# A selective-scan and mixture-of-experts layer: conv taps as broadcast rows, a reordered start and fourth unit, and accumulating transfers for five batches

## The chip, the cores and the metric

The kernel runs on one core of a Trainium2 chip. The metric is the device time of one execution in microseconds (us).

## The reference

The input is 8 batches of 1024 tokens with 128 features each. The layer is a Mamba-like block with a residual and a layer norm, and then a top-2-of-8 mixture of experts with a residual and a layer norm:

```
def _L0_attn_ref(u, ...):
    x = u @ Win + b_in
    x = _depthwise_conv3_same(x, convw, convb)      # 3 taps along the tokens
    x = silu(x)
    # selective scan, 16 states per feature:
    dt = softplus(x @ Wdt + bdt); Bm = x @ Wb + bb; Cm = x @ Wc + bc
    #   h = exp(dt * A) * h + dt * Bm * x ;  y = sum over the 16 states of h * Cm
    z = silu(u @ Wg + bg)
    return x_ssm * z @ Wout + bout
def _L0_ffn_ref(x, Wg, W1, W2, W3):
    # gate logits, top 2 of 8 experts, softmax over the two
    # expert e: (silu(x @ W1[e].T) * (x @ W2[e].T)) @ W3[e].T, hidden size 341
    # the two experts' outputs are added with their gates
x = layernorm(x + attn(x));  x = layernorm(x + ffn(x))
```

## The kernel before

The work has four stages, each one a list of instructions per engine, written out in full and ordered by semaphores alone. Every engine takes its own list in order, so an instruction that waits holds up all that stands behind it on that engine.

**The start.** Weights and the first batch are loaded by SP's and ACT's queues. TensorE (PE) transposes the first batch. The conv is folded into the input projection: `win_tap[:, k, :]` is `Win` with its columns multiplied by tap k. For that VectorE (DVE) makes three diagonal matrices of the taps (`tap_diag`), PE multiplies them by ones (`make_taps`), and DVE multiplies the result by `win`. Then come, for batch 0, the projection to x (`project_x`), the silu on ScalarE (ACT), the projections to z, dt and B/C, all through the PSUM tile `ps_s`, and the softplus of dt in pieces (`abs_dt`, `relu_dt`, `exp_dt`, `ln_dt` on ACT, `sum_dt` and `mul_dtx` on DVE). `evacuate_bc` and `round_bc` bring B and C out of PSUM and round them, and `low_bc` takes their low part. ACT's `exp`/`ln` and its `silu` need different tables, and a change of table is an instruction of its own.

**The scan.** It has 8 batches of 16 units, one unit n per state (`rows(body)`). In unit n PE spreads row n of B over the partitions (`broadcast_b`, L744, into `ps_b[n % 2]`), DVE multiplies it by dt*x (`drive_of`, L1272) and runs the recurrence over 1024 tokens (`scan`, L1281), ACT makes the decay for a unit ahead (`decay_of`, L996), GpSimd (POOL) multiplies the state by C (L598), and PE adds the product of four units earlier into `ps_y` (`add_state`, L723). Between these the next batch is projected and the earlier one finished. In unit 0 the next batch is transposed (`transpose_u`, `evacuate_u`), in units 1 to 3 it is projected to x, and in unit 4 it gets its silu and its z: PE's list has in unit 4 the broadcast of unit 4, `add_state(b, 0)`, `project_z(b + 1)`, and then the broadcast of unit 5. `add_state(b, 0)` overwrites `ps_y` and so waits until ACT has copied the batch before out of it (`evacuate_y`, L1087). ACT's list has in unit 4 `silu_x(b + 1)`, `evacuate_y(b - 1)`, `silu_z(b + 1)`. In batches 0 and 1 ACT and POOL also take apart the expert weights into a high and a low part, one piece per unit (`LOWS`, `LOW_AT`, `stage_low` L1047, L606).

**The experts.** Tokens have been scattered by expert into `x_sorted`. 144 slots of 128 rows follow (`all_slots`), 88 for batches 0 to 4 and 56 for batches 5 to 7. A slot is a transpose, the two hidden projections, silu, product, transpose, and the output projection; DVE's last step of a slot is `evacuate_y(s)` (L1559), and POOL computes the target rows (`row_of`, L626) and scatters the 128 rows (`scatter_y`, L633) to `y_rows` in DRAM, which holds two rows for each token. `X_RING` = 8 input and `Y_RING` = 8 output buffers let POOL fall behind DVE. From slot 95 on, one batch in eight slots is mixed: SP loads both rows of all tokens (`load_y`, 1 MB, into `y_two`), POOL adds the two (`pair`, L639) and adds the sum to the layer's residual `x1` (`add_rows`, L644), and for batches 0 to 2 DVE takes the statistics of the second layer norm five slots after the load (`mix_stats_of`, L1564, which waits on `mix_added`), then a root in small steps (`ROOTS`), and the rows are normalised in the slots too. For batch 3 only the two additions are made there, for batch 4 only the load.

**The tail.** After the last slot DVE takes the statistics of batch 3, and then for batches 4 to 7 pairs (L1615), adds (L1620) and takes statistics, 5.7 us for each; ACT normalises and SP stores.

## Time and profile before

| | |
|---|---|
| median of 3 runs | 945.21 us (944.78 to 952.2) |
| profiled execution | 947.98 us, its span 946.1 us |
| start, to the first scan | 0 to 42.3 us |
| scan, 128 units | 42.3 to about 590 us |
| experts, 144 slots | about 590 to 912.6 us |
| tail | 912.6 to 946.1 us |

The span runs from the first instruction to the end of the last; the profiled execution's own time is 1.9 us longer, and 2.8 us longer than the median. Busy time of an engine is the time in which one of its instructions was executing.

### The profile page before, as it was taken

The page shows a single profiled execution, that of the slowest core. Times are in us where ns is not written, and L with a number is a line of the kernel's source. Part 1 is how long each engine was busy: PE and PEld are TensorE (multiplying, and loading weights), DVE is VectorE, ACT ScalarE, POOL GpSimd, SP SyncE. Part 2 cuts the span into 40 slices and gives each one's busy share as a digit, 9 for nine tenths or more (in the row PEclk, how much of TensorE's full clock was granted, in tenths as well). Part 3 has the DMA queues.
Part 4 walks back from the last instruction along what each step waited for, and adds up shares of the span by engine and source line. Part 5 has one row for each costly group of instructions (what it writes and reads, how often), then busy time and mean ns, then how long its engine had stood idle before and what let it go on. Part 6 is the DMA issues. An engine that isn't in the chain of part 4 may idle for free.

```text
span 946.1 us, 15423 instructions
## 1 busy us (share of the span) xinstructions
PE 780.2 (82%) x4275; PEld 604.6 (64%) x4275; DVE 809.4 (86%) x1342; ACT 528.5 (56%) x1148; POOL 686.7 (73%) x596
## 2 busy tenths in 40 slices
PE   5587887977987987978879578999998999999950
PEld 2244445655555556546537457999998999998940
DVE  1399979889999999899899996799698777889877
ACT  2566459349367475665574266555554555545745
POOL 3069877556789888888888587688888887898630
PEclk9677787697786895995985565999999999999975
DMA  1375435435456455456457383222327423433345
GB/s 36 130 305 159 156 114 160 150 131 177 144 159 189 156 169 176 151 154 189 149 158 251 124 260 98 66 77 80 95 78 225 124 80 111 153 106 105 82 142 169
DMA packets 97393, 135.73 MB, mean 143 GB/s; under 512 B 11472, under 2 KB 73568, under 8 KB 96480
## 3 DMA queue, kind: packets, MB, share of 16 engines
q1 hardware_dynamic: 85584, 112.49, 38.0%
q0 software_dynamic: 8704, 17.97, 5.6%
q10 hardware_dynamic: 3024, 4.29, 1.5%
q8 instruction: 38, 0.62, 0.3%
q14 instruction: 43, 0.35, 0.1%
HBM read 106.72 MB, written 28.00 MB: 142 GB/s over the span
## 4 chain that ended last, share of the span: by engine, by line
PE 41%; ACT 16%; POOL 14%; DVE 13%; issue 12%; DMA 3%; POOLq 0%; DVEq 0%; ACTq 0%
PE ps_y L723 7%; POOL prod L598 6%; PE ps_b L744 4%; PE ps_s L675 4%; PE ps_b L855 4%; DVE state L1281 3%; ACT decay L996 3%; PE ps_s L893 3%; PE ps_s L688 3%; PE ps_b L857 3%; PE ps_b L883 3%; PE ps_b L856 3%; POOL y_rows L633 3%; PE ps_s L895 2%; PE ps_s L756 2%
## 5 line engine op out<-in xcount | busy, mean ns | idle before, releaser
L598 POOL TENSOR_TENSOR prod<-state,c_all 128x1024 f32<-128x1024 f32 x128 | 315.1, 2462 | 139.7 <-DVE state L1281 129.9
L1281 DVE TENSOR_TENSOR_SCAN state<-decay,ps_b 128x1024 f32<-128x1024 f32 x128 | 292.3, 2283 | 3.1
L723 PE MATMUL ps_y<-ident,prod 128*128 128x128 f32 x1024 | 175.7, 327 | 13.6 <-ACT yz L1087 13.6
L723 PEld LDWEIGHTS ps_y<-ident,prod 128*128 128x128 f32 x1024 | 139.7, 168 | 70.7 <-issue 63.6
L633 POOL DMA_INDIRECT y_rows<-y_slot,y_row x144 | 150.0, 1041 | 45.9 <-DVE y_slot L1559 28.0
L1272 DVE TENSOR_TENSOR ps_b<-dtx,ps_b 128x1024 f32<-128x1024 f32 x128 | 156.1, 1220 | 31.0 <-PE ps_b L744 30.2
L996 ACT ACTIVATE decay<-dt,a_dn 128x1024 f32<-128x1024 f32 x128 | 142.3, 1141 | 31.7 <-DVE state L1281 30.4
L744 PE MATMUL ps_b<-bc_split,pick 64*128 64x512 f32 x256 | 115.1, 536 | 44.9 <-DVE state L1281 40.8
L576 POOL DMA_INDIRECT x_sorted<-x_row,place x128 | 130.8, 1022 | 29.2 <-issue 27.8
L1182 ACT ACTIVATE act<-ps_b 128x341 f32<-128x341 f32 x144 | 65.7, 456 | 145.6 <-PE ps_b L857 144.4
L855 PE MATMUL ps_b<-w_hi,x_hi 128*128 x288 | 112.1, 389 | 10.3 <-DVE x_lo L1543 9.6
L744 PEld LDWEIGHTS ps_b<-bc_split,pick 64*128 64x128 f32 x256 | 47.4, 231 | 103.8 <-DVE state L1281 60.4
L857 PE MATMUL ps_b<-w_hi,x_lo 128*128 x288 | 92.0, 319 | 0.0
L856 PE MATMUL ps_b<-raw,x_hi 128*128 x288 | 91.8, 319 | 0.0
L1543 DVE TENSOR_TENSOR x_lo<-ps_s,x_hi 128x128 fp32r<-128x128 f32 x144 | 41.8, 290 | 52.1 <-ACT x_hi L1178 50.1
L1548 DVE SCALAR_TENSOR_TENSOR hid<-act,x_slot,ps_b 128x341 f32<-128x341 f32 x144 | 82.2, 571 | 2.9 <-PE ps_b L857 2.0
L1553 DVE TENSOR_TENSOR hid_lo<-ps_b,hid_hi 128x384 fp32r<-128x384 f32 x144 | 79.3, 551 | 0.4 <-ACT hid_hi L1186 0.4
L893 PE MATMUL ps_s<-w,hid_hi 128*128 x432 | 75.1, 282 | 1.2 <-DVE y_slot L1559 1.2
L1186 ACT CAST hid_hi<-ps_b 128x384 fp32r<-128x384 f32 x144 | 70.0, 486 | 1.3 <-PE ps_b L883 1.3
L883 PE MATMUL ps_b<-ident,hid 128*128 128x128 f32 x432 | 70.6, 272 | 0.1
L893 PEld LDWEIGHTS ps_s<-w,hid_hi 128*128 128x128 f32 x432 | 66.6, 189 | 1.7 <-issue 1.5
L895 PE MATMUL ps_s<-w,hid_lo 128*128 x432 | 64.4, 258 | 0.0
(204 smaller groups left out, 1309.9 us busy)
## 6 DMA issues: line engine op xcount, KB each, us to landing
c_all<-c_rows SPq DMA_DIRECT2D x128, 512.0 KB, 3.8
x_slot<-x_sorted SPq DMA_DIRECT2D x144, 65.0 KB
y_two<-y_rows SPq DMA_DIRECT2D x8, 1024.0 KB, 5.9
u_in<-in_L_attn_u_dram SPq DMA_DIRECT2D x8, 512.0 KB, 7.3
u_res<-in_L_attn_u_dram SPq DMA_DIRECT2D x8, 512.0 KB, 5.9
x_rows<-x_row SPq DMA_DIRECT2D x8, 512.0 KB, 3.8
out_dram<-x SPq DMA_DIRECT2D x8, 512.0 KB
raw<-in_L_ffn_W_dram SPq DMA_DIRECT2D x2, 1365.0 KB, 11.2
```

Source lines behind the costliest of these rows:

```text
L576: nc.gpsimd.indirect_dma_start(x_sorted[:, :], bass.IndirectOffsetOnAxis(place[b % ROWS][:, k, j:j + 1], 0), x1_row[b % ROWS][:, j, :], No ...
L598: nc.gpsimd.tensor_tensor(prod[:, n % RING, :], state[:, n % RING, :], c_all[:, n % C_RING, :], ALU.mult).then_inc(prod_ready, 1)
L633: nc.gpsimd.indirect_dma_start(y_rows[:, :], bass.IndirectOffsetOnAxis(y_row[:, s % ROW_RING:s % ROW_RING + 1], 0), y_slot[:, i, :], None) ...
L723: ins = nc.tensor.matmul(ps_y[:, j * P:(j + 1) * P], prod[:, n % RING, j * P:(j + 1) * P], ident[:], is_transpose=True, start=n == 0 and j ...
L744: ins = nc.tensor.matmul(ps_b[n % 2][:, s], pick[:, n, :], bc_split[par][:, s], start=True, stop=True)
L855: nc.tensor.matmul(dst, a_hi, b_hi, start=start, stop=False)
L856: nc.tensor.matmul(dst, a_hi, b_lo, start=False, stop=False)
L857: return nc.tensor.matmul(dst, a_lo, b_hi, start=False, stop=stop)
L893: nc.tensor.matmul(ps_yo, hid_hi[:, p, c * P:(c + 1) * P], chunk(c, True), start=c == 0, stop=c == HC - 1)
L996: nc.scalar.activation(decay[:, n % RING, :], dt[par][:], ACT.Exp, scale=a_dn[:, n:n + 1]).then_inc(decay_ready, 1)
L1272: nc.vector.tensor_tensor(ps_b[n % 2][:], dtx[par][:], ps_b[n % 2][:], ALU.mult).then_inc(drive_ready, 1)
L1281: nc.vector.tensor_tensor_scan(state[:, n % RING, :], decay[:, n % RING, :], ps_b[n % 2][:], 0.0, ALU.mult, ALU.add).then_inc(state_ready, 1)
```

## The change

1. Taps: the host hands over the conv weights twice, by feature and by tap. `tap_rows` is loaded as three rows, each broadcast to 128 partitions, and one DVE instruction of 128x384 makes `win_tap`. The diagonals, PE's product and the three small multiplications go. `Win` and the taps are loaded first on ACT's queue, the other first loads stay on SP's.
2. The start: ACT loads the silu table before anything else, rounds the bias `bout` ahead of the silu, and loads the exp/ln table right behind the silu. B/C are projected first, into `ps_b[1]`, then dt; batch 0's z is projected into `ps_y` only in unit 0, behind the broadcasts of units 0 and 1, and its silu is taken in unit 4. The relu of batch 0 is on DVE. Batch 1's input is loaded at the start.
3. Unit 4: `evacuate_y` goes ahead of `silu_x` on ACT; `project_z` is split, its first half in unit 4, its second behind the broadcast of unit 5.
4. The low parts: 18 pieces of up to 456 or 512 columns, in units 5 to 8, 14 and 15 of batch 0 and 1, 2, 5, 7, 14 and 15 of batches 1 and 2, staged in `x1_row[2]` alone.
5. Mixing: for batches 0 to 4 `load_y`, `pair` and `add_rows` are replaced by two POOL transfers of 512 KB that add into `x1` as they land (`add_choice`), the second 4 slots after the first and behind its landing; the statistics are 8 slots after the first (slot 93 + 8b). Batch 4 is mixed so too, with its transfers at slots 125 and 129. `y_two` holds batches 5 to 7. In the tail DVE takes the statistics of batches 3 and 4, and pairs and adds for 5 to 7.

```diff
-        first_loads = [(win[:], Win), (b_in_c[:], col(b_in)), (wg[:], Wg), (bg_c[:], col(bg)), (cw[:], convw), (cb[:], col(convb))]
+        tap_loads = [(win[:], Win), (tap_rows, convw[1:2, :].broadcast_to([P, taps * P]))]
+        first_loads = [(b_in_c[:], col(b_in)), (cw[:], convw[0:1, :].rearrange("o (p k) -> (o p) k", k=taps)), (cb[:], col(convb)),
+                       (bg_c[:], col(bg)), (wg[:], Wg)]
...
-            return slots[0] + 7 + 8 * b
-        PAIR_AT, ADD_AT, STATS_AT = 1, 3, 5
+            return slots[0] + 5 + 8 * b
+        SECOND_AT, STATS_AT = 4, 8
...
+        PIECE = 456
+        LOWS = [(k, c, min(w, n - c)) for k, w, n in ((0, PIECE, EH), (1, PIECE, EH), (2, HALF, E * HP)) for c in range(0, n, w)]
+        LOW_AT = [(0, n) for n in (5, 6, 7, 8, 14, 15)] + [(b, n) for b in (1, 2) for n in (1, 2, 5, 7, 14, 15)]
...
+        def bc_bank(b):
+            return ps_s if b else ps_b[1]
...
 (SP)
+            sp.wait_ge(ut_in, 1)
+            sp.dma_start(u_in[:], u_v[1]).then_inc(u_loaded, 16)
...
 (POOL)
+            def add_choice(b, k):
+                if k == 0:
+                    last = first_slot[group_of[b]] + slots[group_of[b]]
+                    for r in range(Y_RING):
+                        wait(pool, y_saved[r], 16 * (-(-(last - r) // Y_RING)))
+                    wait(pool, x1_loaded, 16)
+                else:
+                    wait(pool, y_first[b], 16)
+                nc.gpsimd.dma_start(x1_of(b), y_v[b][:, :, k, :], accum_op=ALU.add).then_inc((y_first, y_second)[k][b], 16)
...
                 for b in range(MIXED):
-                    if s == MIX_AT(b) + PAIR_AT:
-                        pair(b)
-                    if s == MIX_AT(b) + ADD_AT:
-                        add_rows(b)
+                    if s == MIX_AT(b):
+                        add_choice(b, 0)
+                    if s == MIX_AT(b) + SECOND_AT:
+                        add_choice(b, 1)
...
 (PE, start)
-            make_taps()
-            pe.wait_ge(tap_ready, taps)
+            pe.wait_ge(tap_ready, 1)
             project_x(0)
-            project_z(0)
             pe.wait_ge(w_loaded, WEIGHTS)
+            project_bc(0)
             nc.tensor.transpose(ps_y[:, 0:E], wgate[:], ident[0:E, 0:E]).then_inc(wgate_in, 1)
             project_dt(0)
-            project_bc(0)
             pe.wait_ge(pick_ready, 1)
-            pe.wait_ge(wgate_ready, 1)
...
 (PE, units)
-                    broadcast_b(b, par, n)
+                    if not (first and n == 1):
+                        broadcast_b(b, par, n)
+                    if first and n == 0:
+                        broadcast_b(b, par, 1)
+                        project_first_z()
+                    if not last and n == 5:
+                        project_z(b + 1, 1)
...
                         if n == 4:
-                            project_z(b + 1)
+                            project_z(b + 1, 0)
...
 (ACT, start)
-            act.preload_act_table_set(EXP_LN)
+            act.preload_act_table(ACT.Silu)
+            for dst, src in tap_loads:
+                act.dma_start(dst, src).then_inc(taps_loaded, 16)
...
+            act.wait_ge(w_loaded, WEIGHTS)
+            nc.scalar.copy(ones_r[:], ones[0:2 * TWO, :])
+            nc.scalar.copy(bout_r[:], bout_v).then_inc(bout_hi, 1)
             silu_x(0)
-            silu_z(0)
-            act.wait_ge(w_loaded, WEIGHTS)
+            act.preload_act_table_set(EXP_LN)
+            evacuate_bc(0)
+            round_bc(0, 0)
             act.wait_ge(wgate_in, 1)
             nc.scalar.copy(wgate_t[:], ps_y[:, 0:E]).then_inc(wgate_ready, 1)
-            nc.scalar.copy(ones_r[:], ones[0:2 * TWO, :])
-            nc.scalar.copy(bout_r[:], bout_v).then_inc(bout_hi, 1)
             abs_dt(0)
-            relu_dt(0)
-            evacuate_bc(0)
-            round_bc(0, 0)
             exp_dt(0)
...
 (ACT, units)
                         if n == 4:
+                            if first:
+                                silu_z(0)
+                            else:
+                                evacuate_y(b - 1)
                             silu_x(b + 1)
-                            if not first:
-                                evacuate_y(b - 1)
                             silu_z(b + 1)
...
 (DVE)
+            def first_relu():
+                wait(dve, dtabs_ready, 1)
+                nc.vector.tensor_scalar(dt_relu[:], ps_s[:], bdt_c[:], 0.0, ALU.add, ALU.max).then_inc(dtrelu_ready, 1)
...
+            dve.wait_ge(taps_loaded, 16 * len(tap_loads))
+            nc.vector.tensor_tensor(win_tap[:], tap_rows.rearrange("p (k m) -> p k m", k=taps),
+                                    win[:].unsqueeze(1).broadcast_to([P, taps, P]), ALU.mult).then_inc(tap_ready, 1)
...
             def mix_stats_of(b, j):
-                wait(dve, mix_added, b + 1)
+                if b < MIXED:
+                    wait(dve, y_second[b], 16)
+                else:
+                    wait(dve, mix_added, b - MIXED + 1)
```

## Rows read from the trace of the kernel before

**Rows 1.** The page: busy us (share of the span) xinstructions.

```profile
PE 780.2 (82%) x4275; PEld 604.6 (64%) x4275; DVE 809.4 (86%) x1342; ACT 528.5 (56%) x1148; POOL 686.7 (73%) x596
```

**Rows 2.** Timeline, the start: start us, us, engine line op, [idle before, releaser].

```profile
4.22 4.14 POOL L543 TENSOR_SCALAR_AFFINE_SELECT prod<-prod 64x2048 f32<-64x2048 f32 x2
...
7.36 1.01 ACT L940 COPY u_pad<-ps_s 128x1024 f32<-128x1024 f32 x1 [5.28 <-PE ps_s L669]
...
11.38 8.08 PE L688 MATMUL ps_s<-u_pad,win_tap 128*128 128x512 f32 x12 [0.78 <-DVE win_tap L1453]
...
19.62 1.28 ACT L948 ACT_TABLE_LOAD   x1 [11.25 <-PE ps_s L688]
...
22.38 2.62 PE L675 MATMUL ps_s<-u_pad,wg 128*128 128x512 f32 x4 [2.92 <-ACT xs L950]
...
26.30 3.75 PE L675 MATMUL ps_s<-xs,wdt 128*128 128x512 f32 x4 [1.09 <-ACT z L955]
...
32.35 1.90 PE L675 MATMUL ps_s<-xs,wbc 128*64 128x512 f32 x4 [2.30 <-ACT dt_relu L966]
...
36.38 1.05 ACT L970 ACTIVATE dt_abs<-dt_abs 128x1024 f32<-128x1024 f32 x1
...
42.34 2.29 DVE L1281 TENSOR_TENSOR_SCAN state<-decay,ps_b 128x1024 f32<-128x1024 f32 x1
```

**Rows 3.** The waits: us in total, times, longest us.

```profile
DVE ps_b L1272 <- PE ps_b L744: 30.2, 20, 5.1
```

**Rows 4.** Timeline, unit 1 of batch 0: DVE's drive.

```profile
46.71 1.23 DVE L1272 TENSOR_TENSOR ps_b<-dtx,ps_b 128x1024 f32<-128x1024 f32 x1 [2.08 <-PE ps_b L744]
```

**Rows 5.** Timeline, units 4 and 5 of batches 1, 4 (three middle rows) and 6.

```profile
126.54 1.23 DVE L1272 TENSOR_TENSOR ps_b<-dtx,ps_b 128x1024 f32<-128x1024 f32 x1 [5.15 <-PE ps_b L744]
...
324.81 1.02 ACT L1087 COPY yz<-ps_y 128x1024 f32<-128x1024 f32 x1
...
326.87 1.88 PE L675 MATMUL ps_s<-u_pad,wg 128*128 128x512 f32 x4
...
329.46 1.23 DVE L1272 TENSOR_TENSOR ps_b<-dtx,ps_b 128x1024 f32<-128x1024 f32 x1 [1.02 <-PE ps_b L744]
...
464.30 1.23 DVE L1272 TENSOR_TENSOR ps_b<-dtx,ps_b 128x1024 f32<-128x1024 f32 x1 [2.63 <-PE ps_b L744]
```

**Rows 6.** Timeline, slots 97 to 99, while batch 0 is mixed.

```profile
812.12 0.41 DVE L1559 TENSOR_REDUCE y_slot<-ps_s 128x128 f32<-128x256 f32 x1
...
814.18 0.41 DVE L1559 TENSOR_REDUCE y_slot<-ps_s 128x128 f32<-128x256 f32 x1
...
815.60 0.29 DVE L1564 BATCH_NORM_STATS2 stats<-x 128x6 f32<-128x128 f32 x1 [1.01 <-POOL x L644]
...
816.95 0.41 DVE L1559 TENSOR_REDUCE y_slot<-ps_s 128x128 f32<-128x256 f32 x1
```

**Rows 7.** Timeline, slots 121 and 122, POOL's last addition and DVE.

```profile
865.25 2.38 POOL L644 TENSOR_TENSOR x<-x,y_two 128x1024 f32<-128x1024 f32 x1
...
865.51 0.42 DVE L1559 TENSOR_REDUCE y_slot<-ps_s 128x128 f32<-128x256 f32 x1
...
866.11 1.57 DVE L1593 SCALAR_TENSOR_TENSOR mix_off<-mix_moments,mix_rs 128x16 f32<-128x16 f32 x1
...
868.74 0.41 DVE L1559 TENSOR_REDUCE y_slot<-ps_s 128x128 f32<-128x256 f32 x1
```

**Rows 8.** The page: POOL's scatters of slots, busy us, mean ns of one.

```profile
L633 POOL DMA_INDIRECT y_rows<-y_slot,y_row x144 | 150.0, 1041 | 45.9 <-DVE y_slot L1559 28.0
```

**Rows 9.** POOL's scatters of tokens (L576, 65 KB each): time to landing.

```profile
DMA to landing us min/median/max: 2.3/3.8/7.6
```

**Rows 10.** The tail, tile y_two: time to landing of its three loads.

```profile
DMA to landing us min/median/max: 5.4/7.8/10.1
```

**Rows 11.** Timeline, the tail: SP's loads, and DVE's pair for batch 5.

```profile
915.82 2.64 SPq L494 DMA_DIRECT2D y_two<-y_rows  x3
...
922.29 1.22 DVE L1615 TENSOR_TENSOR y_two<-y_two 128x1024 f32<-128x1024 f32 x1
```

More of the change, by code:

```diff
@@ L157, in build @@
         y_t = yz
-        tap_diag = prod[:, 2, 0:taps * P].rearrange("p (k m) -> p k m", k=taps)
+        tap_rows = prod[:, 2, 0:taps * P]
         bout_v = state[0:2 * TWO, RING - 1, 0:HALF]
@@ L275, in build @@
         x1_loaded = sem("x1_loaded")
[L276 removed]
+        y_first = [sem(f"y_first{i}") for i in range(B - LATE_Y)]
+        y_second = [sem(f"y_second{i}") for i in range(B - LATE_Y)]
+        y_loaded = {b: sem(f"y_loaded{b}") for b in range(B - LATE_Y, B)}
         mix_paired, mix_added = sem("mix_paired"), sem("mix_added")
@@ L441, in body @@
                     load_c(b, par, n)
-                    if n == 0 and not last:
+                    if n == 0 and not first and not last:
                         wait(sp, ut_in, b + 1)
@@ L486, in group_sorted @@
                             sp.wait_ge(sent, scattered_before(b, NT))
-            def load_y(b):
-                if b >= Y_BATCHES:
-                    sp.wait_ge(mix_added, b - Y_BATCHES + 1)
-                last = first_slot[group_of[b]] + slots[group_of[b]]
-                for r in range(Y_RING):
-                    wait(sp, y_saved[r], 16 * (-(-(last - r) // Y_RING)))
-                sp.dma_start(y_of(b), y_v[b]).then_inc(y_loaded[b], 16)
             def store(b):
@@ L512, in _ @@
                 load_slot(s, s % X_RING)
-                for b in range(MIXED + 1):
-                    if s == MIX_AT(b):
-                        load_y(b)
-                    if b < EARLY and s == NORMAL_AT[b] + NT + 5:
+                for b in range(EARLY):
+                    if s == NORMAL_AT[b] + NT + 5:
                         store(b)
@@ L520, in _ @@
                 store(b)
-            for b in range(MIXED + 1, B):
-                load_y(b)
+            for b in range(MIXED, B):
+                for r in range(Y_RING):
+                    wait(sp, y_saved[r], 16 * (-(-(S - r) // Y_RING)))
+                sp.dma_start(y_of(b), y_v[b]).then_inc(y_loaded[b], 16)
             for b in range(EARLY, B):
@@ L677, in project @@
                     ins.then_inc(done, 1)
-            def make_taps():
-                wait(pe, diag_ready, taps)
-                nc.tensor.matmul(ps_b[0][:, 0:taps * P], ones[:], tap_diag.rearrange("p k m -> p (k m)"),
-                                 start=True, stop=True).then_inc(tap_in, 1)
             def project_x(b, pieces=range(2 * taps)):
@@ L954, in silu_z @@
                 wait(act, yz_ready, b - ROWS + 1)
-                nc.scalar.activation(z[b % ROWS][:], ps_s[:], ACT.Silu, bias=bg_c[:]).then_inc(z_ready, 1)
-                act.preload_act_table_set(EXP_LN)
+                nc.scalar.activation(z[b % ROWS][:], (ps_s if b else ps_y)[:], ACT.Silu, bias=bg_c[:]).then_inc(z_ready, 1)
+                if b:
+                    act.preload_act_table_set(EXP_LN)
             def abs_dt(b):
@@ L1232, in _ @@
             act.preload_act_table_set(EXP_LN)
+            for b in range(EARLY, MIXED):
+                mix_deviation(b)
             for b in range(EARLY, B):
-                mix_deviation(b)
+                if b >= MIXED:
+                    mix_deviation(b)
                 for j in range(NT if b < B - 1 else NT // 2):
@@ L1653, in mix_moments_of @@
                     mix_piece(b, i)
-            mix_moments_of(EARLY)
+            for b in range(EARLY, MIXED):
+                mix_moments_of(b)
+            for b in range(EARLY, MIXED):
+                mix_offset(b)
             for b in range(MIXED, B):
-                pair(b)
-                if b != MIXED + 1:
+                dve.wait_ge(y_loaded[b], 16)
+                y = y_of(b)
+                nc.vector.tensor_tensor(y[:, :, 1, :], y[:, :, 1, :], y[:, :, 0, :], ALU.add).then_inc(mix_paired, 1)
+                if b > MIXED:
                     mix_offset(b - 1)
-                add_rows(b)
+                dve.wait_ge(mix_paired, b - MIXED + 1)
+                nc.vector.tensor_tensor(x1_of(b), x1_of(b), y[:, :, 1, :], ALU.add).then_inc(mix_added, 1)
                 mix_moments_of(b)
-                if b == MIXED:
-                    mix_offset(b)
             mix_offset(B - 1)
```

70 lines of the change are left out of this document (30 added, 40 removed).

## The prediction

> **What bounds the kernel now.** I read the page first. DVE is busy for 86% of the span, PE for 82% [rows 1]. The stages have different limits, so I went through the timeline stage by stage. In the scan DVE sets the pace: a unit is a drive of 1.23 us and a recurrence of 2.29 us [rows 2, 5], 3.5 us together, and whatever else DVE must do or wait for is added to it. The waits view gives what it waits for: nearly all of it is PE's broadcast of B, 30.2 us in 20 places [rows 3]. In the start no engine is busy for long. It is one chain, and every link on it counts in full: to the first scan at 42.34 [rows 2]. In the slots PE, ACT and DVE hand one tile round a ring of 2.06 to 2.07 us (812.12 to 814.18 [rows 6]), and POOL has room beside it. In the tail DVE works nearly without a gap. So the change touches four places in which the path runs, and each is costed by itself, against the profiled execution of 947.98 us. That one lies 2.8 us over the median of 945.21; the sum is taken off the median for the forecast.
>
> **The start.** Taps: in the kernel before, the first product for x starts at 11.38, while the transposed batch is in SBUF at 7.36 + 1.01 = 8.37 [rows 2]. The diagonals, PE's product and two of three multiplications leave the chain. What is left is one DVE multiplication with two SBUF inputs; a third of a 1.23 us instruction (1024 columns [rows 5]) and a fixed part makes some 0.5 us. It may have to wait for POOL: its two selects over `prod` hold from 4.22 to 8.36 [rows 2], and in the slots a small DVE instruction with SBUF inputs took 1.57 us beside POOL's addition [rows 7]. So the product starts between 8.4 and 8.9; I take 8.9 and have 2.5 us.
>
> The silu table, 1.28 us [rows 2], is loaded at 0.8 while nothing is there to do: 1.3 us. z leaves the chain: dt starts at 26.30 in place of 22.38 [rows 2], 3.9 us. Between the end of dt (26.30 + 3.75 = 30.05) and the exp at 36.38 lie 6.3 us: abs, relu, B/C's projection, its copy and its rounding [rows 2]. Only abs stays, 1.1 us, as PE stood for 2.30 us for it and the relu together: 5.2 us less. The relu on DVE runs beside ACT's exp and ln, of 1.05 us each [rows 2]; it costs nothing while it is shorter than those two. B/C's projection, 1.9 us, and the gate's transpose, 0.3, now stand ahead of dt: 2.2 us back. The table for exp, 1.28, runs beside B/C's projection of 1.9. Sum: 2.5 + 1.3 + 3.9 + 5.2 - 2.2 = 10.7 us.
>
> Its bounds: x's twelve products took 8.08 us, and dt's four 3.75 against z's four in 2.62 [rows 2], so PE's speed changes on the way. If x and B/C all ran at dt's pace of 0.94 a product, that would be 11.3 in place of 8.08 and 3.75 in place of 1.90: 5.1 us more, and 5.6 left. With dt at z's pace (1.1 less), and the product at 8.4, it is 12.3. I keep 6 to 12.3.
>
> **Units 1 and 2 of batch 0.** DVE waits 2.08 us and 1.10 us there [rows 4] because the broadcasts stand behind a transpose that waits for a late input, and a projection. The broadcast of unit 1 now goes first, and the input is loaded 30 us ahead. Behind it come z's four products and the transpose. z lies where PE has the 3.5 us of a unit; the broadcast of unit 2 is due only at the end of the scan of unit 1. I count both waits as gone, 3.2 us, with 2 as the lower bound, since z's four products may take 2.62 or 3.75 [rows 2].
>
> **Unit 4.** Eight waits of DVE on the broadcast are touched, from the first at 46.71 [rows 4] to the last at 464.30 [rows 5]: the two above, and one behind unit 4 in each of batches 1 to 6: 5.15, 2.84, 0.99, 1.02, 2.57 and 2.63 us, 15.2 in all. The rows of batch 4 show how it comes about: ACT copies `ps_y` at 324.81, behind the silu of x; then PE can add the state, then it projects all of z from 326.87 for 1.88 us, and only then comes the broadcast, so the drive starts at 329.46, 1.02 late [rows 5]. With the copy first it ends before the silu does, since the last state of the batch before is added in unit 3, ahead of the last products of x that the silu waits for. The added state then lies beside the silu (1 us), and half of z, 0.94, goes behind the broadcast (1 more). So the broadcast is 1.9 us earlier and the wait of 1.02 is gone. Where PE is at the pace of dt's 3.75 [rows 2], twice the 1.88, both parts double: 3.8 earlier in a chain that was up to 5.15 late. The table for the silu now comes behind the copy, which may make the silu up to 1.28 us later. I leave 2.2 us of the 15.2 standing: 13 us, between 7 (only the halved z counts) and 15.2. What is late next is the gate of the batch before in unit 6: it waits for PE's transposes behind ACT's silu of z. That silu is earlier than before by about 1 us, since z's second half ends earlier; if it were not, DVE would wait there for what the silu is late.
>
> **The low parts.** POOL's and ACT's work is nearly the same, 18 pieces for 16. Moved into batch 2, and into units 14 and 15, they stand beside DVE's small routing steps, which read SBUF twice. Nothing above counts a gain from it. The cost is zero if POOL ends a piece within the unit; a collision is priced by [rows 7], where a small instruction took 1.57 us and its slot was 1.2 longer: 1.2 lost for each. Six pieces lie in batch 2: 0 to 7 us. I take 0, and keep 3 for the range.
>
> **The slots.** The five slots in which POOL's additions hold the ring are 0.70, 0.67, 0.70, 1.36 and 1.16 us longer than 2.07: the first runs from 814.18 to 816.95 [rows 6], the last from 865.51 to 868.74 [rows 7]. In the first three DVE waits for `add_rows` (1.01 us [rows 6]); in the other two a DVE instruction is held while POOL reads SBUF [rows 7]. Together 4.6 us, which go with the additions. In their place POOL has ten transfers, and DVE waits for the landing of the second in batches 0 to 2. No row shows such a transfer. Its issue on POOL: a scatter of 128 rows takes 1.04 us [rows 8]; these have 1024 rows, so the cost lies between 1 and, if it grew with the rows, 8.3 us. POOL stands idle for 45.9 us ahead of its 144 scatters [rows 8], 0.3 us a slot with all its other work in; in slots without tokens' scatters I estimate 0.5, 4 us in eight slots. It may fall behind by eight slots, 16.5 us, less a landing of up to 7.6 [rows 9]: some 9 us. Two transfers at 2.4 us each, what POOL's addition took [rows 7], fit. I take 2.4; the issue is then hidden.
>
> Landing: a scatter of 65 KB lands 3.8 us after its issue (2.3 to 7.6) [rows 9], a load of 1024 KB in 5.4 us when it is the first of three [rows 10]. An adding transfer of 512 KB must read its target too. Bounds: 3.8 and, with both ends together and the issue, 3.8 + 5.4 + 2.4 = 11.6. I take 7.5, near the load of the same number of bytes read. The wait is due four slots after the issue, 8.3 us, less 1.4 because POOL issues behind its scatter of that slot: 6.9. So DVE waits 0.6 us in each of three batches, 1.8 in all. The slots give 4.6 - 1.8 = 2.8 us; with landings at 11.6 they would give 4.6 - 14.1 = -9.5.
>
> The Trainium skill, "DMA: Bandwidth & Descriptors", section "Anatomy of one DMA", puts a transfer from GpSimd at about 2.0 us and its bytes at 436 GB/s. For 512 KB that is an estimate of 3.2 us, below the lower bound; by it no wait would be left and the sum would be 1.8 us more.
>
> **The tail.** DVE takes the statistics of batch 4 where it paired and added before, so two instructions of 1.22 go. But the loads for batch 5 start at 915.82 as before [rows 11], and the first lands 5.4 us later [rows 10], at 921.2; the pair started at 922.29 [rows 11]. So of 2.4 us only 1.1 can come: 1.0.
>
> **Sum:** 10.7 + 3.2 + 13 + 2.8 + 1.0 = 30.7 us; 947.98 gives 917.3, the median 945.21 gives 914.5.
>
> **The rivals.** (a) The transfers land late: 11.6 us. All else holds, the sum is 10.7 + 3.2 + 13 - 9.5 + 1.0 = 18.4, time 926.8. For it: the source is read in rows of 512 bytes, and every byte of the target is read and written. Against: twice as many bytes of plain load come in 5.4 us [rows 10]. 15%.
>
> (b) The other side, slower than before. Issuing 1024 rows costs POOL 8.3 us. Two of them are 16.6 us where eight slots leave POOL 4: 12.6 us over, in five batches 63, less the 9 of slack: 54 us lost, against 32.5 from the other places with the additions gone: 966.7. It decides from where the loss passes 32.5, at about 6.2 us for each issue. For it: POOL's cost may well be per row. Against: nothing in the trace, as 128 rows cannot be split into a fixed part and a part per row. 6%.
>
> (c) Unit 4 gives little: PE stays at the slower of its two paces there and the silu is later by the table. Then only the halved z counts, 7 us in place of 13: 920.5. For it: four of the six waits are over 2.5 us, more than the products cost at the faster pace. 15%.
>
> (d) The low parts collide with DVE's routing in batch 2, and the start gives 7: 30.7 - 3 - 3.7 = 24: 921.2. 14%.
>
> (e) The change does not do what it says in the start: the taps' rows or `Win`, now on ACT's queue, land after 8.9, or the start's weights hold up the silu, which now waits for all of them; the start then gives no more than 5: 920.2. 5%.
>
> **How the numbers follow.** The forecast, 914.5, has 45%. Its own bounds go from 905 (12.3 + 3.2 + 15.2 + 4.6 + 1.1 = 36.4 gives 908.8, and 3 us for other waits on PE, of the 30.2 [rows 3]) to 922. With (c), (d) and (e), which end at 920 to 921, and most of (a), at 927, the range of 906 to 928 leaves out (b) and some of the ends. Faster by over 1% (below 935.8; 1% is about what a measurement of this kernel can tell from no change) has 90%, within 1% 4%, for two of the misfortunes together or an issue of 5 to 6 us; slower by over 1% 6%, which is (b).
>
> **What would show it.** The first scan near 31.6; no wait of DVE over 0.3 in units 1 and 2; after unit 4 waits of DVE below 1 us in batches 1 to 6; the copy of `ps_y` ahead of the silu. POOL's transfers: their length, near 2.4, and their landing, near 7.5; the idle time ahead of DVE's L1564 in the first slot of statistics; no slot of 3 us. Batch 5's pair 8.6 us after the last slot's end. Wrong would make it: transfers of over 6 us on POOL, a wait of 4 us or more at each of the three statistics, or new waits of DVE in batch 2.

## The result

| | before | after |
|---|---|---|
| median of 4 runs each, us | 947.13 | 915.58 |
| profiled execution / span, us | 947.98 / 946.1 | 907.56 / 905.8 |
| first scan starts | 42.34 | 28.19 |
| `y_slot` first to last (144 slots) | 595.20 to 912.15 | 562.73 to 873.83 |

The ratio is 0.957 (95% interval 0.9529 to 0.9611); it rests on the runs of 907.56 and 908.44 us and leaves out the other two, 922.72 and 924.46 us, taken for disturbed. But a repeat of the same kernel (f4) took 923.7 to 926.1 us in all six runs, at a ratio of 0.9741: the longer form is the kernel's own, and what sets it apart is the main finding below. The forecast was 914.5, within 906 to 928; the profiled execution, by the same sum, was to be 917.3.

Between the two profiled executions 40.3 us went: 14.2 in the start, 18.3 between first scan and first slot, 5.8 in the slots and 2.0 behind the last slot. The forecast was 10.7, 16.2, 2.8 and 1.0, 30.7 in all.

**The start.** Timeline of after: start us, us, engine line op, [idle before, releaser]. These answer to [rows 2].

```profile
5.96 0.67 DVE L1471 TENSOR_TENSOR win_tap<-prod,win 128x384 f32<-128x384 f32 x1 [5.96 <-DMA prod<-in_L_attn_convw_dram]
7.39 1.01 ACT L954 COPY u_pad<-ps_s 128x1024 f32<-128x1024 f32 x1 [5.31 <-PE ps_s L673]
8.54 6.85 PE L687 MATMUL ps_s<-u_pad,win_tap 128*128 128x512 f32 x12 [1.20 <-POOL prod L546]
...
16.99 1.90 PE L679 MATMUL ps_b<-xs,wbc 128*64 128x512 f32 x4 [1.60 <-ACT xs L964]
18.98 1.98 PE L679 MATMUL ps_s<-xs,wdt 128*128 128x512 f32 x4
...
22.22 1.06 ACT L984 ACTIVATE dt_abs<-dt_abs 128x1024 f32<-128x1024 f32 x1
22.40 1.28 DVE L1278 TENSOR_SCALAR dt_relu<-ps_s,bdt_c 128x1024 f32<-128x1024 f32 x1
...
28.19 2.29 DVE L1305 TENSOR_TENSOR_SCAN state<-decay,ps_b 128x1024 f32<-128x1024 f32 x1
```

x starts at 8.54, where 8.9 was taken. It takes 6.85 us for 8.08, and dt 1.98 for 3.75. TensorE's granted clock is in the windows view (PEclk, 1.00 is 2.4 GHz, 0.50 is 1.2, ahead of the last two columns). Here it is before, for x and for dt, and then after, for the same two:

```profile
11.40:19.40 8.00, 8.00 (x12) 3.17 (x12) 1.05 (x1) 0.00 (x0) 0.00 (x0) 1.00 0.00 0
26.30:30.00 3.70, 3.70 (x4) 1.14 (x4) 0.68 (x1) 2.03 (x4) 0.00 (x0) 0.50 0.00 0
```

```profile
8.60:15.30 6.70, 6.70 (x12) 2.73 (x12) 1.82 (x2) 0.82 (x2) 2.64 (x15) 1.00 0.28 77
19.00:20.90 1.90, 1.90 (x5) 0.66 (x4) 0.00 (x0) 1.87 (x2) 0.00 (x0) 1.00 0.01 2
```

dt's gain goes with the clock, 0.50 before and 1.00 after; it is 1.96 to 1.98 in each of the 13 profiled executions with the new taps. x's does not: the granted clock is 1.00 in both, and in the same 13 executions x takes anything from 6.78 to 8.11 us. Why is open, and x's 1.2 us belong to this execution.

**The waits of the scan.** The same line of the waits view as [rows 3], and then unit 4 of batch 4 against [rows 5].

```profile
DVE ps_b L1296 <- PE ps_b L752: 9.3, 8, 2.5
```

```profile
294.29 1.01 ACT L1101 COPY yz<-ps_y 128x1024 f32<-128x1024 f32 x1 [0.66 <-PE ps_y L731]
...
296.77 1.09 PE L731 MATMUL ps_y<-ident,prod 128*128 128x128 f32 x8
...
298.08 1.12 PE L679 MATMUL ps_s<-u_pad,wg 128*128 128x512 f32 x2 [0.22 <-ACT xs L964]
...
299.67 1.22 DVE L1296 TENSOR_TENSOR ps_b<-dtx,ps_b 128x1024 f32<-128x1024 f32 x1
```

30.2 us of waits in 20 places have become 9.3 in 8. The copy of `ps_y` ends at 295.30, before the state is to be added at 296.77, and the drive at 299.67 waits for nothing. All eight touched waits are gone. So are some 5 us in units that the sum didn't name: unit 8 of batches 1, 5 and 6 is 1.0, 0.6 and 0.9 us shorter from scan to scan, and units 0 and 1 of batch 2 together 2.0.

**What got worse.** Batch 3 took 70.77 us (from scan to scan, 215.8 to 286.6), 4.75 more than before, while batch 4 took 64.64, 1.26 less. Both are in the windows view. Rows 1 to 3 are batch 3, rows 4 to 6 batch 4.

```profile
215.80:247.00 31.20, 25.77 (x124) 15.40 (x124) 31.06 (x30) 16.57 (x24) 29.18 (x18) 0.99 0.45 152
247.00:257.30 10.30, 10.30 (x26) 5.22 (x25) 9.65 (x9) 7.58 (x27) 7.77 (x6) 0.50 0.64 170
257.30:286.60 29.30, 23.12 (x107) 17.61 (x106) 26.78 (x28) 18.40 (x35) 20.97 (x12) 0.71 0.50 158
286.60:317.80 31.20, 24.82 (x119) 14.60 (x118) 31.05 (x30) 15.74 (x25) 27.97 (x17) 1.00 0.43 153
317.80:328.10 10.30, 9.16 (x44) 4.84 (x42) 10.21 (x10) 10.24 (x28) 8.16 (x6) 1.00 0.63 192
328.10:351.20 23.10, 17.57 (x75) 13.96 (x75) 22.43 (x25) 14.08 (x31) 19.79 (x11) 0.59 0.62 191
```

In batch 3 the clock was at 1.2 GHz from 247.0 to 257.3, in batch 4, at the same distance from the batch's first scan, at 2.4. What follows from it, in the timeline of batch 3:

```profile
246.13 2.95 PE L679 MATMUL ps_s<-xs,wdt 128*128 128x512 f32 x4 [2.32 <-DVE x_row L1322]
...
255.11 2.98 PE L679 MATMUL ps_s<-xs,wbc 128*64 128x512 f32 x4
...
258.78 1.23 DVE L1296 TENSOR_TENSOR ps_b<-dtx,ps_b 128x1024 f32<-128x1024 f32 x1 [1.24 <-PE ps_b L752]
...
263.41 1.41 DVE L1344 TENSOR_TENSOR off<-less_mean,rstd 128x8 f32<-128x8 f32 x1 [1.08 <-ACT rstd L1043]
...
273.10 2.36 POOL L601 TENSOR_TENSOR prod<-state,c_all 128x1024 f32<-128x1024 f32 x1
273.15 3.38 DVE L1289 TENSOR_TENSOR bc_split<-bc_val,bc_split 32x1024 fp32r<-32x1024 f32 x1
```

and the same steps in batch 4:

```profile
316.71 1.98 PE L679 MATMUL ps_s<-xs,wdt 128*128 128x512 f32 x4 [2.32 <-DVE x_row L1322]
...
322.57 1.90 PE L679 MATMUL ps_s<-xs,wbc 128*64 128x512 f32 x4 [0.51 <-ACT dt_relu L980]
...
330.84 0.20 DVE L1344 TENSOR_TENSOR off<-less_mean,rstd 128x8 f32<-128x8 f32 x1
...
339.37 1.22 DVE L1289 TENSOR_TENSOR bc_split<-bc_val,bc_split 32x1024 fp32r<-32x1024 f32 x1
```

The two projections are 1 us longer each. DVE waits 1.24 us for a broadcast behind the second. ACT waits 3.51 us for the same projection and is late with `rstd`: DVE waits 1.08 for it, and its tiny step takes 1.41 for 0.20. And GpSimd, which in batch 4 is a scatter behind (its product starts at 340.24, 0.87 behind DVE's low part), is now on time: its product starts at 273.10, 0.05 ahead of DVE's low part of B and C, which takes 3.38 us in place of 1.22 and ends 1.07 behind the product. Unit by unit batch 3 is 0.7, 1.3, 2.4 and 2.2 us longer than batch 4 in units 8, 10, 11 and 13, and 0.6 shorter in unit 14.

**The slots.** Around batch 0's second transfer: GpSimd's timeline, then DVE's first statistics ([rows 6]), then the page's line.

```profile
776.62 1.73 POOL L648 DMA_DIRECT2D x<-y_rows  x1
777.65 1.04 POOL L629 TENSOR_SCALAR y_row<-x_slot,dump 128x1 uint32<-128x1 f32 x1
...
779.99 0.33 POOL L629 TENSOR_SCALAR y_row<-x_slot,dump 128x1 uint32<-128x1 f32 x1
```

```profile
783.15 0.41 DVE L1581 TENSOR_REDUCE y_slot<-ps_s 128x128 f32<-128x256 f32 x1
783.48 0.28 DVE L1589 BATCH_NORM_STATS2 stats<-x 128x6 f32<-128x128 f32 x1
```

```profile
x<-y_rows POOLq DMA_DIRECT2D x10, 512.0 KB, 6.6
```

A transfer costs GpSimd 1.73 us, lands after 6.6, at 783.2, and DVE's statistics at 783.48 wait for nothing. The slots of 2.7 to 3.4 us are gone: from slot 89 on none takes over 2.3.

### The profile page after: what moved, and what is told of

It is laid out like the page before. It is cut to its first block, busy times and chain, and to the rows that moved or that the text cites. A ratio compares the mean times of both kernels' runs of the same rounds, so it can differ in the third digit from the quotient of the medians.

```text
span 905.8 us, 15401 instructions
## 1 busy us (share of the span) xinstructions
PE 758.9 (84%) x4273; PEld 596.0 (66%) x4273; DVE 807.3 (89%) x1336; ACT 526.4 (58%) x1148; POOL 686.5 (76%) x600
## 4 chain that ended last, share of the span: by engine, by line
PE 39%; DVE 23%; issue 16%; ACT 13%; POOL 5%; DMA 3%; DVEq 0%; POOLq 0%; ACTq 0%; SPq 0%
DVE state L1305 9%; DVE ps_b L1296 8%; PE ps_b L869 5%; PE ps_s L907 4%; PE ps_b L897 4%; PE ps_b L871 4%; PE ps_y L731 4%; PE ps_b L870 4%; PE ps_s L909 3%; POOL y_rows L636 3%; ACT decay L1010 3%; PE ps_b L752 3%; ACT yz L1028 2%; PE ps_s L764 2%; ACT x_row L1051 2%
## 5 line engine op out<-in xcount | busy, mean ns | idle before, releaser
L636 POOL DMA_INDIRECT y_rows<-y_slot,y_row x144 | 147.7, 1026 | 43.5 <-DVE y_slot L1581 24.3
L752 PE MATMUL ps_b<-bc_split,pick 64*128 64x512 f32 x256 | 112.7, 526 | 47.6 <-DVE state L1305 45.7
```

What stands on the lines that cost most here:

```text
L636: nc.gpsimd.indirect_dma_start(y_rows[:, :], bass.IndirectOffsetOnAxis(y_row[:, s % ROW_RING:s % ROW_RING + 1], 0), y_slot[:, i, :], None) ...
L752: ins = nc.tensor.matmul(ps_b[n % 2][:, s], pick[:, n, :], bc_split[par][:, s], start=True, stop=True)
```

## The experiments

Each ran 5 or 6 times, beside 11 runs of the kernel before on the same chip; its median was 947.42, 947.43 and 950.81 us for the three groups of four, and the third group was on another chip than the first two. "Low level in units 7 to 9" is short for PEclk 0.50 in a stretch that begins some 30 us behind the batch's first scan (29 to 34 us, but for one of 25).

### The parts, taken back one at a time

**e1**

```
-MIXED = group_of.count(0)
+MIXED = group_of.count(0) - 1
-nc.gpsimd.dma_start(x1_of(b), y_v[b][:, :, k, :], accum_op=ALU.add)
+load_y(b) on SP; pair(b) and add_rows(b) on GpSimd, as before
```

> The changed kernel with its mixing undone: loads of both rows by SP, additions on POOL, batch 4 in the tail, as before. Theory (the parts add up as the two traces show): the five long slots come back (4.6 us of excess over 2.07) with what else the slots lost (5.8 us in all), and the tail is 1.9 us longer, so 7.7 us over the changed kernel, 915.3 against 907.6; the waits of DVE on POOL's addition are again 1 us in batches 0 to 2. Rival (the slots are shorter for another reason, the moved weights' pieces or PE's clock): only the tail's 1.9 us come back, 909.5, with the additions hidden in the slots.

915.77 us profiled, ratio 0.9726 (0.9684 to 0.9768), median 920.4 of 915.8 to 930.6. Slots 317.2 us for 311.1 and 1.7 more behind them, with batch 3 as in after (70.80). The transfers are worth some 8 us: the theory's size, over twice the 3.8 forecast.

**e2**

```
-if not last and n == 5: project_z(b + 1, 1)
-if n == 4: project_z(b + 1, 0)
+if n == 4: project_z(b + 1)
 ACT, unit 4: silu_x(b + 1) ahead of evacuate_y(b - 1) again
```

> The changed kernel with unit 4 as before: the silu of x ahead of the copy of ps_y, and all of z projected in unit 4. Theory (the order in unit 4 is what the waits were): DVE again waits for the broadcast behind unit 4 in batches 1 to 6, 15.2 us in all, 0.5 to 1 us less if batch 1 now has no low part beside it: 922 against 907.6. Rival (the large waits of 5.15, 2.84, 2.57 and 2.63 us were PE's lower clock at that point, which other parts of the change moved): each wait is about 1 us, as it was in batches 3 and 4, 6 us in all, 913.6.

917.84 us (916.3 to 921.0), ratio 0.9702 (0.9676 to 0.9727), between the two. Its profile has the waits behind unit 4 back, 11.3 us in six batches (11.8 in scan-to-scan distances), and in units 7 to 9 only three short stretches at the low level (3.4 us each, in batches 3, 5 and 6, as the kernel before has them; unit 8 is 0.6 to 0.9 longer there and nothing follows). So against the profiled execution of after it lost 11.8 and gained batch 3's 5 to 6: I had not known of the second.

**e4**

```
-LOW_AT = [(0, n) for n in (5, 6, 7, 8, 14, 15)] + [(b, n) for b in (1, 2) for n in (1, 2, 5, 7, 14, 15)]
+LOW_AT = [(0, n) for n in range(5, 11)] + [(1, n) for n in range(11)]     # and 16 pieces of EH // 5
```

> The changed kernel with the weights' low parts in the 16 pieces and the places of before (units 5 to 10 of batch 0, 0 to 10 of batch 1). Theory (their place does nothing for the path, as POOL is late for nobody): within 1 us of the changed kernel, 907.6. Rival (POOL and ACT fall behind when a piece stands in every unit of batch 1): 2 to 4 us more, 911, with waits of DVE in batches 0 and 1, such as the 0.91 us at unit 8 of batch 1 of the kernel before, and the recurrences of batch 1 waiting for decays.

910.35 us profiled, ratio 0.9669 (0.9617 to 0.972); three runs at 910 to 913 and three at 923 to 926. Its batch 3 is without the loss (64.81), and still the time isn't below after's: in unit 11 of batch 0 `sum_dt` took 4.32 us, held by two instructions of GpSimd in a row, so that the unit is 7.69 for 4.58, and that of batch 1 7.06 for 4.65.

```profile
68.78 1.35 POOL L608 TENSOR_TENSOR raw<-raw,x_row 128x546 fp32r<-128x546 f32 x1
69.22 4.32 DVE L1273 TENSOR_TENSOR dt<-dt_relu,dt_abs 128x1024 f32<-128x1024 f32 x1
```

The new places save these 5.5 us. Against that stands unit 14 of batch 1, 4.70 here for 6.06, for a reason that is open, so that batches 0 to 2 together are 4.7 us longer than in after. The rival's 911 was met, but by a collision and not by waits for GpSimd or for the decays.

**e5**

```
+if n == 13 and not last:
+    wait(pool, bclo_ready, b + 2)      # GpSimd's product behind DVE's low part
```

> The changed kernel, and POOL's product of unit 13 waits until DVE has taken the low part of B and C of the next batch. In the changed kernel that DVE instruction took 3.38 us in place of 1.22 in batches 2 and 3, where POOL's product started 0.08 us behind the recurrence and DVE's instruction 0.15 behind it. Theory (whoever reads SBUF first holds the other for its whole instruction): both take 1.22 us, 4.3 us gained, 903.3; POOL's product of unit 13 starts 1.3 us later in batches 0 to 3, in a unit that is 4.8 us long, and nobody waits for it. Rival (POOL is late from then on and PE and the ring of four states wait for it): the gain is lost again in units 14 and 15, 907.6 or more.

919.48 us (917.7 to 920.8), ratio 0.9709 (0.9684 to 0.9733). The gain didn't come. The gate worked: unit 13 of batches 2 and 3 took 5.12 for 7.29 and 7.30, and the low part 1.22 each time. But four batches, 3 to 6, now had the low level in units 7 to 9, 68.4 to 69.9 us each for 64.6. Here is batch 4 of it from its first scan on:

```profile
286.20:317.50 31.30, 26.95 (x132) 16.48 (x131) 31.13 (x31) 17.10 (x27) 27.91 (x17) 0.99 0.45 152
317.50:327.80 10.30, 10.30 (x26) 4.88 (x24) 9.57 (x9) 7.23 (x24) 8.01 (x6) 0.50 0.62 182
```

So the spread of the runs and this loss had one candidate: how many batches meet the low level in units 7 to 9 for 10 us or more. The fall at 247.0 in batch 3 follows a gap of 2.32 us, in which TensorE waited for DVE's `x_row`; but batches 2 and 4 to 6 have the same gap and no fall. The next four kernels test it.

### The idle stretch filled

**f4**: the changed kernel, unchanged.

> The changed kernel once more, unchanged, for its own spread on this chip. If the lower clock level in units 7 to 9 is what sets apart its runs, they fall in a group near 908 us (one batch or none with it) and one near 922 us (batches 3 to 6 with it), with a difference of three to four times 4 us and a lower mean granted clock in the second. If they differ for some other reason, the times spread evenly, or the clock is the same in both.

923.82 us, all six from 923.68 to 926.12, ratio 0.9741 (0.971 to 0.9771). So the changed kernel was in its long form every time. The profile has the low level in units 7 to 9 in batches 2, 4 and 6, which take 72.34, 71.85 and 71.89 us, and not in 3 and 5 (64.80, 64.63); the expectation had it in all of 3 to 6. The two runs of 922.72 and 924.46 us of the first four have no profile; their times and clocks (0.848 and 0.844, here 0.841 to 0.849) fit this form. Rows 1 and 2 are batch 4, rows 3 and 4 batch 5:

```profile
287.90:317.20 29.30, 26.45 (x129) 16.26 (x127) 29.12 (x29) 15.87 (x18) 25.94 (x17) 0.97 0.45 147
317.20:330.90 13.70, 12.87 (x28) 6.06 (x28) 11.59 (x11) 8.58 (x31) 10.03 (x7) 0.50 0.63 174
359.70:389.00 29.30, 23.94 (x118) 14.20 (x116) 29.13 (x29) 15.03 (x17) 26.07 (x17) 1.00 0.43 148
389.00:402.70 13.70, 11.30 (x52) 6.27 (x52) 13.56 (x13) 12.80 (x41) 11.50 (x8) 0.99 0.73 207
```

**f1**

```
+def add_nothing(count):                     # zeros, added to ps_y
+    for _ in range(count):
+        nc.tensor.matmul(ps_y[0:64, 0:P], ident[0:64, 64:128], ident[0:64, 0:P], start=False, stop=False, ...)
 if n == 8:
     if not first:
+        add_nothing(8)
         wait(pe, res_ready, b)
```

> The changed kernel with eight TensorE matmuls of zero added into the accumulator of y (64x64 by 64x128) in unit 8 of batches 1 to 6, just ahead of the wait for the residual, where TensorE was idle for 2.32 us (L679 waits for x_row). The result is unchanged. Theory (TensorE's pace): batch 3 of the changed kernel took 70.77 us against 64.64 in batch 4 because the granted clock was at its lower level from 247.0 to 257.3 us, so that the projections of units 8 to 10 came late, and because VectorE's low part then met GpSimd's product (3.38 instead of 1.22 us). Every batch is open to this, and runs of 920 us are those in which batches 3 to 6 all have it. With the idle stretch filled, the clock stays up in units 8 to 10 of all batches, batches 3 to 6 take 64.6 us each, the profiled time is 901 to 904 us, and the runs lie within 4 us of each other. Rival (the clock's fall has another cause, or the late units do): batch 3, or batches 3 to 6, still take 68 to 71 us and the runs lie between 907 and 925 us as before, or later by the 0.3 us that the fillers delay the projection.

904.09 us: five runs from 903.20 to 904.32, one at 919.96 (clock 0.843 for 0.857); ratio 0.9527 (0.9493 to 0.9561), 19.7 us under f4 on the same chip. Batches 3 to 6 take 64.83, 64.59, 64.58 and 64.60. In batch 4 the filler takes most of the idle time, and the clock stays up (the windows row, units 7 to 9):

```profile
308.97 1.96 PE L757 MATMUL ps_y<-ident 64*64 64x128 f32 x16
...
311.35 1.12 PE L679 MATMUL ps_s<-xs,wdt 128*128 128x512 f32 x2 [0.42 <-DVE x_row L1328]
```

```profile
311.00:321.50 10.50, 9.55 (x42) 5.12 (x42) 10.40 (x10) 10.14 (x33) 8.63 (x6) 1.00 0.68 186
```

**g2**: the same filler in unit 2 instead.

```
-add_nothing(8) in unit 8
+if n == 2 and not first:
+    add_nothing(8)                          # behind project_x
```

> A control for the filler: the same eight matmuls of zero, but in unit 2 of batches 1 to 7, where TensorE isn't idle for long; the idle 2.32 us of unit 8 are left as they were. Theory (the idle stretch ahead of the projection of dt is what lets the clock fall): batches with the clock at the lower level in units 7 to 9 are found again, and the time is 907 to 926 us, most runs over 915. Rival (any small shift of the work breaks a pattern that repeats from batch to batch, wherever the added matmuls are): 902 to 906 us in all runs, as with the filler.

923.68 us (921.9 to 923.8), ratio 0.9721 (0.9694 to 0.9747). g1 below, with the filler in unit 8 and z whole, took 903.35 on the same chip. The low level in units 7 to 9 is back, in batches 2 and 6 for 10.2 us each and in 3 to 5 for 3 to 7. Some of its time is its own: in four batches the filler holds up a broadcast for 1.3 to 1.6 us, 5.7 in all. That is far from the 19 to 20 us between the two, and the low level is back in the trace: the place of the filler decides, not its presence, and the rival falls. That the added work comes in the idle stretch, and that the clock then stays up, is shown; that a fall takes an idle stretch of one exact shape isn't, as batches 2 and 4 to 6 of after have the same gap without one.

**f3**

```
+if n == 11 and not last: add_nothing(4)
+if n == 12 and not last: add_nothing(8)
```

> The filler of unit 8, and four such matmuls of zero in unit 11 and eight in unit 12 of batches 0 to 6, where TensorE is busy for 0.1 to 0.6 of a unit and the clock was at its lower level from there to the end of each batch. Theory: the clock stays up through units 12 to 15, the waits of 0.5 us in unit 14 of batches 4 to 6 and of 1.4 us in batch 1 go, and the time is 2 to 4 us below the filler of unit 8 alone. Rival: what bounds units 13 and 14 is VectorE's own work (the low part, gate, offset and residual), so that the filler gives nothing, or it costs 1 to 3 us where the transposes of unit 13 stand behind it.

903.67 us, all six from 902.30 to 906.26, ratio 0.9532 (0.9501 to 0.9564). The mean clock rose from 0.857 to 0.875, but not where it was meant to. Here is the low level behind unit 10 in batch 4, in f1 and then in f3:

```profile
322.85:346.80 23.95, 20.24 (x79) 16.18 (x79) 23.30 (x26) 13.96 (x31) 20.66 (x11) 0.50 0.59 184
```

```profile
330.00:347.00 17.00, 15.51 (x61) 12.90 (x62) 16.36 (x19) 7.05 (x12) 13.92 (x8) 0.50 0.63 198
```

The filler won some 7 us at 2.4 GHz in units 11 and 12, which take as long as in f1 (4.75 and 3.6 us), so there the higher clock is worth nothing. Behind them TensorE stands for 3.57 us, and from 330.0 on the clock is down as before. Unit 14 of batches 3 to 6 takes 5.43 to 5.45 us in both, with a wait of DVE for the broadcast of 0.46 to 0.48 us behind it in both. So f3 doesn't tell what a higher clock in units 13 to 15 would give, nor whether DVE's own work bounds them.

**f2**: e5's gate and f1's filler.

> The same filler, and GpSimd's product of unit 13 waits for VectorE's low part of B and C (the edit of the run before that gave no gain). Theory: that gate did what it should, since unit 13 of batches 2 and 3 fell from 7.28 and 7.30 to 5.12 us, but its run had the clock at the lower level in units 7 to 9 of all of batches 3 to 6, four times 3.75 us. With both, no batch has either loss: batch 2 takes 64.1 to 65.4 us, batches 3 to 6 about 64.6, and the profiled time is 899 to 902 us, 1 to 3 below the filler alone. Rival (the gate itself makes later units late, through GpSimd, which starts the next product late): 915 to 920 us again, or 2 to 10 above the filler alone.

904.23 us (903.4 to 911.9), ratio 0.9552 (0.9513 to 0.959). No long batches, so the rival's times are out; but no gain over f1 either: batch 2 is 1.5 us shorter (unit 13 takes 5.12), and batch 3 1.6 longer, for a broadcast that comes 1.43 late behind its unit 1. Why, I leave open; the same place in batch 4 of e4 waits 1.85 without the gate.

### The parts again, with the filler

**g1**: f1, and z whole in unit 4 again, with the copy still first.

```
-if not last and n == 5: project_z(b + 1, 1)
-if n == 4: project_z(b + 1, 0)
+if n == 4: project_z(b + 1)
```

> The changed kernel with the filler of unit 8, and both halves of z in unit 4 again, with ScalarE's copy of y still first there: one of the two halves of the edit to the fourth unit. With the whole edit undone the six batches 1 to 6 were 3.3, 1.3, 1.0, 1.3, 2.8 and 3.4 us longer than with the filler, 13 us in all. Theory (as in the prediction: the half of z that stands ahead of the additions of y and the next broadcast costs TensorE 1.2 to 1.9 us in a unit where it has less than that to spare, and the copy the rest): moving only z back gives up 4 to 8 us, about 910 us. Rival (it is the order of the copies alone, z is hidden): under 906 us. Rival 2 (the split of z alone did it): 915 us or more.

903.35 us (901.2 to 904.9), ratio 0.9509 (0.948 to 0.9537): no slower than f1. The first rival is right. With the copy done early the whole z fits ahead of the broadcast:

```profile
294.41 1.99 PE L679 MATMUL ps_s<-u_pad,wg 128*128 128x512 f32 x4 [0.42 <-ACT xs L968]
...
296.33 0.73 PE L752 MATMUL ps_b<-bc_split,pick 64*128 64x512 f32 x2
...
297.69 1.22 DVE L1300 TENSOR_TENSOR ps_b<-dtx,ps_b 128x1024 f32<-128x1024 f32 x1
```

With the filler in, all that unit 4 gave comes from two lines on ACT. What z's split alone would give, with the copy still late, was not run.

**g3**

```
-SECOND_AT, STATS_AT = 4, 8
+SECOND_AT, STATS_AT = 6, 8
```

> The changed kernel with the filler of unit 8, and each batch's second accumulating transfer two slots later (SECOND_AT 6 for 4). With the filler alone the transfer was issued at 771.89 us and landed 6.7 us later, at 778.6, and the first statistics that need it stood at 778.82: 0.2 us to spare. Theory (the landing sets the statistics, the margin is that small): two slots, 4.1 us, later it lands 3.9 us late in each of the three early batches, VectorE waits there 3 to 4 us three times, and the time is 9 to 12 us longer, 913 to 916 us. Rival (the landing is much quicker when the queue is empty, or slots catch up): under 908 us.

923.2 us (918.9 to 933.7), ratio 0.9706 (0.9675 to 0.9736). The waits are as the theory has them:

```profile
DVE stats L1595 <- DMA x<-y_rows: 11.6, 3, 3.9
```

but the slots take 18.1 us more than f1's. TensorE stands too while DVE waits, and the clock, at 1.00 throughout these slots in f1, fell: the means are

```profile
778.00:790.00 12.00, 9.11 (x57) 8.72 (x56) 6.48 (x20) 3.58 (x10) 8.01 (x11) 0.86 0.86 130
790.00:812.00 22.00, 18.96 (x122) 18.37 (x122) 14.32 (x47) 8.41 (x24) 14.26 (x18) 0.84 0.56 96
812.00:835.00 23.00, 19.87 (x139) 19.34 (x138) 16.64 (x55) 9.02 (x25) 14.30 (x18) 0.93 0.54 94
```

Behind each wait two slots take 2.4 to 3.5 us for 2.07. A wait of 3.9 us cost about 5.5 in three slots, and slots 124 and 132 another 1.7 together.

**g4**: f1, and the old order of the first units.

```
+project_z(0) ahead of project_dt(0), in ps_s; project_bc(0) behind it, in ps_s
-first_relu() on DVE
+relu_dt(0) on ACT
-act.preload_act_table_set(EXP_LN) behind silu_x(0)
+the same behind silu_z(0)
```

> The changed kernel with the filler of unit 8 and the old order of the first units: z before dt in the same bank, the exponential set of tables loaded after z, both parts of dt on ScalarE, B and C last. The taps as broadcast rows and the early load of the Silu table stay. Theory: of the 14.15 us that the first scan came earlier, 5.4 lie ahead of x (2.84 x starts earlier, 1.23 its faster pace, 1.28 the table) and 8.8 in the order behind x, so that the first scan starts at 36 to 37 us instead of 28.2 to 28.6 and the time is 912 to 913 us. Rival (the order gave little, for the projections would run at TensorE's faster pace in either): the first scan before 33 us, under 909 us.

912.0 us profiled, ratio 0.9642 (0.9588 to 0.9696); three runs at 912, three at 924 to 927 (clock 0.837 to 0.842), so with the filler, too, there is a longer form (f1 has one such run of six); none of these was profiled, and whether it is the low level in units 7 to 9 again isn't shown. First scan at 36.00 for 28.56 in f1. From the silu of x to the first scan it has 18.98 us (17.02 to 36.00), after has 12.76: 6.2 for the order. The expectation had 8.8 for the order; most of the rest was TensorE's pace: dt took 1.96 here and 3.75 in [rows 2], z 1.99 and 2.62.

## Why the forecast held, step by step

The forecast of 914.5 us lies between the two forms in which the changed kernel runs, 908 and 923, and hit the median of 915.58 by luck: two runs of each form were in it. The sum itself was too small. The profiled execution came 9.7 us below its 917.3; without the loss in batch 3 the parts gave some 46 us, against 30.7 forecast and 36.4 with every part at its upper end. Two errors offset each other: almost every part was put too low, and a loss was left out.

- **The start: 10.7 forecast, 14.2 measured.** The chain was right, link by link, but 14.2 lies above the stated upper end of 12.3. Its size was off by TensorE's pace: x 1.2 us and dt 1.8 shorter. I had put the lower level in as a loss, and let dt at z's pace in as the upper end only; it ran faster than that, 1.98 for 2.62. x's part is a matter of the single execution (6.78 to 8.11), not of the granted clock. Another 0.4 is x's earlier start.
- **Units 1 and 2 of batch 0: 3.2, measured 3.4.** As worked out.
- **Unit 4: 13, measured 15.8** in scan-to-scan distances (8.70, 6.49, 4.66, 4.68, 6.22 and 6.29 us before, 3.45 and five times 3.56 or 3.57 after), less 0.7 given back in unit 5. The total is 2 us short, and the split of it is a step that failed: "half of z, 0.94, goes behind the broadcast (1 more)" is worth nothing once the copy is first (g1), and rival (c), in which only the halved z counts, was priced on a part without effect. Moving the copy ahead gave everything.
- **The low parts: 0.** No collision in batch 2 was new: its unit 13 took 7.29 us before and after. What I missed is that behind the new start the old places would have cost the 5.5 us that e4 shows in batches 0 and 1.
- **The slots: 2.8, measured 5.8.** The additions' 4.6 went, and a sixth long slot of 2.50; 5.2 of the 5.8 lie behind slot 88, and the other 0.6 is within what that stretch differs between kernels (197.5 to 198.4 us). Issue was 1.73 us where 2.4 was taken, landing 6.6 where 7.5 was; there was no wait of 0.6 in any batch. The margin is 0.3 us, and g3 shows what it protects. Rival (a) needed 11.6. The Trainium skill's rule in "DMA: Bandwidth & Descriptors", section "Anatomy of one DMA", an estimate of 3.2 us for this size, gave the right verdict (no wait) by a wrong number: 6.6 was measured.
- **The tail: 1.0, measured 2.0.** The loads for batch 5 started 3.0 us behind the last `y_slot`, 3.7 before, and landed in the 5.4 us of [rows 10].
- **Not in the sum: other waits on TensorE.** Some 5 us more went in units 0, 1 and 8. The sum had nothing for them, the bounds 3.
- **Not in the sum: the low level in units 7 to 9**, 6.1 us in batch 3 of the profiled execution, 20 in f4. No rival named it. It is a step of its own that failed: I looked for what each edit would leave late, not for what a denser schedule does to TensorE's clock in a part that nothing edited. e2, with the old unit 4, has only short ones that cost under 1 us each, so the new order in unit 4, worth 11.8 us in the same units, seems to open the kernel to it as well; one profile of each can't prove that.

The Trainium skill, "TensorE: Matmul & The Clock Gate", section "HAM oscillation — how this bites in real kernels", describes this kind of loss: waits between bursts of matmuls let the clock drop again and again, and the work behind them runs cold. The windows of f4 and the slots of g3 agree (0.50 over 13.7 us in three batches; 0.84 for 1.00). The gap alone doesn't decide, though: two batches of f4 have it and stay at 2.4 GHz. The Trainium skill, "SBUF — State Buffer", section "SBUF: two separate sides", says that GpSimd and a VectorE instruction with two SBUF inputs exclude each other, and the first to start holds the path to its end; 3.38 us at 273.15, ending 1.07 behind GpSimd's product, agrees.

The shortest version is g1, at 0.9509 of the kernel before where the changed kernel repeated has 0.9741: 2.4% less. f1 and f3, at 0.9527 and 0.9532, can't be told from it by their intervals; f3 kept all six runs within 4 us.

## What to carry to other kernels

When a tuned kernel shows two groups of times, read the granted clock stage by stage in a run of each: here a batch differs by 6 to 7 us through 10 to 14 us at 1.2 GHz. Where an engine idles for 2 us ahead of work on the critical path, adding zeros to an accumulator there is a cheap test, and a second kernel with the same filler elsewhere is the control (less what that filler itself holds up, 5.7 us here). And when an edit has two halves (the copy first, z split), price each as if the other were there: the second half had nothing left to gain.

## What the runs showed that I had not expected

- A wait can cost more than its length where TensorE idles with the waiter: 11.6 us of waits went with 18.1 us (g3).
- Which of two engines starts first decides 2.2 us: GpSimd 0.05 us ahead made DVE's 1.22 us step 3.38. `win_tap`, beside GpSimd's two selects, took 0.56 to 0.67 us in the ten profiled executions in which it started at 5.96 to 6.26, and 2.26 to 2.40 in the three in which it started at 6.37 to 6.51.
- Issuing 1024 rows to accumulate cost GpSimd 1.73 us, against 1.02 for a scatter of 128; the next small instruction is 1.04 long for 0.33, and starts before the issue's recorded end.
